# Padded lookup tables, two more of them looked up, ids spread by TensorE, and a last tile cut in two

## The chip, the cores and the metric

The kernel runs on one core of one Trainium2 chip. The metric is the device time of one execution in microseconds (us). Three runs of the kernel before gave 139.85, 140.27 and 140.37 us.

## The reference: what is computed

It is the interaction part and the top of a recommendation model, on 512 samples. Each sample has 26 ids, one into each of 26 embedding tables of 128 columns (16 tables have 1000 or 1250 rows, ten have 12,500 or 125,000), and a dense vector x of 128 numbers.

```
e[b, f] = tbl_f[ids[b, f]]                     # 26 rows of 128 for every sample
sd[b, f] = e[b, f] . x[b]                      # 26 products with x
pairs[b, (f, g)] = e[b, f] . e[b, g]  (f < g)  # 325 products of pairs
h = concat(x, sd, pairs, x)                    # 607 numbers
h = relu(h @ W_top1 + b_top1)                  # 512
h = relu(h @ W_top2 + b_top2)                  # 256
y = h @ W_top3                                 # 1
```

All data are 32-bit floats.

## The kernel before, in words

**Layout.** `feat` holds, for each sample, 27 columns (x and 26 features) of 128 partitions. One small matmul per sample of `feat` with itself gives all products; the layers then run on tiles of 128 samples, four of them. A feature gets into `feat` in one of two ways.

**Gathered** features: GpSimd issues one indirect DMA per feature and tile (`rows`, L306), and TensorE transposes the rows into the PSUM tile `turned` (L322), up to four features in a *turn*; ScalarE copies them into `feat` (L466).

**Looked up** features: the small table comes into SBUF whole (`tab`, L247), 125 rows to a chunk, 8 or 10 chunks. TensorE multiplies it by one-hot columns, which select the row (L338, a *look*). Six tables serve all 512 samples, four later ones only samples 256 to 511; the first two tiles gather these four, so there are 20 + 20 + 16 + 16 = 72 gathers. For a look three things are made:
- the ids, spread over 125 partitions by a DMA of their own for each table (`idl`, L242);
- the one-hots: VectorE compares ids with row numbers, three chunks an instruction (L542); ScalarE makes the last two chunks as relu(1 - (id - row)^2) (`distance` L452, `onehot` L458);
- the table in two parts that TensorE's fast 32-bit form takes: `high` is a rounding cast (ScalarE, L441) and `low` the rest (VectorE, L549). A look is one matmul per chunk and part, 16 or 20.

**Products and layers.** `gram` (L357) holds the products of 16 samples by four quarters of a tile, a *unit* of 64 matmuls on 32 columns of TensorE each; a tile has two units. VectorE picks the pairs that are wanted, each once, into 14 or 13 + 1 slots (L562, L565), and VectorE and ScalarE spread them into `prod` (L277). Then layer 1 (dense part L370, pairs L382, 4 blocks of k), relu (L487), layer 2 (L394), relu (L495), layer 3 (L404) and a copy of y (L500).

**Order.** One list of steps is written out by hand, and each engine takes its own part of every step in that order. `tab` has two buffers: SP asks for table e when `low` of table e - 2 is made. `onehot`, `high` and `low` have two as well, `turned` three banks. All DMAs but the gathers go through SP's queue.

## Time and profile before

| | |
|---|---|
| median of three runs | 140.27 us |
| span of the profiled execution, first to last instruction | 137.6 us |
| what the median has beyond that span | 2.67 us |
| busy: TensorE, ScalarE, VectorE, GpSimd | 96.6, 78.3, 61.4, 84.7 us |
| TensorE's granted clock, mean over the span | 0.938 of 2.4 GHz |
| bytes moved by SP's queue / by the gathers | 10.09 / 4.72 MB |

The profile shows one execution. Its execution as a whole has no time of its own in it; the runs' median stands for it. Busy time counts an instruction from start to end; two neighbours on ScalarE overlap a little, so a stretch of them is shorter than the sum of their durations. `PE` is TensorE's matmuls, `PEld` its weight loads, `POOL` GpSimd, `SPq` a DMA being issued. A 32-bit matmul that is not of the fast form is two records in the trace.

### The profile page before, as it was taken

How to read it: one execution, taken by the hardware profiler on the slowest of the kernel's cores; microseconds unless marked ns; L12 is line 12 of the kernel's file. 1: busy time of each engine (PE TensorE's matmuls, PEld its weight loads, DVE VectorE, ACT ScalarE, POOL GpSimd, SP SyncE). 2: the span in 40 equal slices, each digit the busy share in tenths (PEclk: the TensorE clock that was granted, in tenths of full speed). 3: DMA queues.
4: the chain of work that ended last, by engine and by line, in shares of the span. 5: the costliest groups of instructions: out<-in, count | busy, mean ns of one | idle time of the engine just before them, and what ended most of it. 6: DMA issues, size and time to landing. Idle time of an engine off the chain costs nothing.

```text
span 137.6 us, 3498 instructions
## 1 busy us (share of the span) xinstructions
PE 96.6 (70%) x1512; PEld 81.0 (59%) x1512; DVE 61.4 (45%) x102; ACT 78.3 (57%) x131; POOL 84.7 (62%) x81
## 2 busy tenths in 40 slices
PE   0002997308984089599579974999986879829994
PEld 0001775106763067487578864888975867829782
DVE  2182938284390845603698027995002710047000
ACT  4005459296941948936899514996540555475322
POOL 4797889788887788787878778788787300000000
PEclk9999999975899658999999999999999999995999
DMA  1654446544496444485444444120222100000000
GB/s 45 131 156 151 150 162 217 152 157 155 157 252 189 160 146 155 155 215 169 156 147 161 151 168 152 48 56 20 62 57 61 39 5 0 0 5 5 5 0 1
DMA packets 6649, 15.04 MB, mean 109 GB/s; under 512 B 2085, under 2 KB 2585, under 8 KB 6634
## 3 DMA queue, kind: packets, MB, share of 16 engines
q1 hardware_dynamic: 4330, 10.09, 22.1%
q0 software_dynamic: 2304, 4.72, 13.0%
q8 instruction: 12, 0.20, 0.6%
q14 instruction: 3, 0.02, 0.1%
HBM read 14.81 MB, written 0.00 MB: 108 GB/s over the span
## 4 chain that ended last, share of the span: by engine, by line
PE 43%; DMA 33%; issue 8%; ACT 7%; DVE 7%; SPq 1%; ACTq 0%
DMA tab<-in_tbl 33%; PE h1p L382 14%; PE gram L357 10%; PE turned L338 8%; PE h2p L394 4%; DVE prod L277 4%; PE turned L322 3%; ACT feat L466 2%; DVE low L549 2%; ACT high L441 2%; PE h2p L404 1%; PE h1p L370 1%; ACT distance L452 1%; PE turned L382 1%; ACT onehot L458 1%
## 5 line engine op out<-in xcount | busy, mean ns | idle before, releaser
L306 POOL DMA_INDIRECT rows<-in_tbl,ids_sb x72 | 83.8, 1163 | 22.9 <-issue 21.6
L338 PE MATMUL turned<-onehot,high 125*128 125x512 f32 (+1 forms) x88 | 23.6, 420 | 28.2 <-ACT feat L466 14.5
L338 PEld LDWEIGHTS turned<-onehot,high 125*128 125x128 f32 x88 | 16.6, 225 | 32.3 <-ACT feat L466 15.4
L542 DVE TENSOR_TENSOR onehot<-idl,rownr 125x1536 fp32r<-125x1536 int32 (+2 forms) x24 | 30.3, 1309 | 8.4 <-DMA idl<-in_ids_looked 8.3
L441 ACT CAST high<-tab 125x1024 fp32r<-125x1024 f32 (+1 forms) x10 | 11.3, 1134 | 25.0 <-DMA tab<-in_tbl 24.9
L549 DVE TENSOR_TENSOR low<-tab,high 125x1024 fp32r<-125x1024 f32 (+1 forms) x10 | 13.3, 1330 | 23.3 <-ACT high L441 23.3
L466 ACT COPY feat<-turned 128x512 f32<-128x512 f32 (+2 forms) x19 | 21.3, 1144 | 0.3 <-PE turned L322 0.3
L382 PE MATMUL h1p<-prod,wp 128*128 128x128 f32 (+1 forms) x120 | 19.8, 303 | 1.7 <-DVE prod L277 1.7
L382 PEld LDWEIGHTS h1p<-prod,wp 128*128 128x128 f32 (+1 forms) x120 | 16.2, 196 | 5.2 <-issue 2.3
L338 PE MATMUL turned<-onehot,low 125*128 125x512 f32 (+1 forms) x88 | 18.9, 361 | 0.0
L357 PE MATMUL gram<-feat 128*27 128x27 f32 x1024 | 13.1, 193 | 7.2 <-issue 5.5
L338 PEld LDWEIGHTS turned<-onehot,low 125*128 125x128 f32 x88 | 15.6, 207 | 2.7
L562 DVE COPY picked<-gram 128x224 f32<-128x224 f32 x8 | 3.1, 390 | 31.3 <-PE gram L357 31.3
L357 PEld LDWEIGHTS gram<-feat 128*27 128x27 f32 x1024 | 11.0, 104 | 9.5 <-issue 7.9
L277 ACT COPY prod<-picked 32x48 f32<-32x48 f32 (+3 forms) x30 | 7.6, 253 | 14.6 <-DVE picked L565 14.3
L473 ACT COPY feat<-turned 128x512 f32<-128x512 f32 (+1 forms) x10 | 10.4, 1036 | 4.3 <-PE turned L338 4.2
L322 PE MATMUL turned<-ident,rows 128*128 128x128 f32 x72 | 11.1, 277 | 1.9 <-issue 1.9
L452 ACT ACTIVATE distance<-idl,rownr_f 125x512 f32<-125x512 int32 (+1 forms) x20 | 11.6, 628 | 0.0
L277 DVE COPY prod<-picked 32x128 f32<-32x128 f32 (+3 forms) x50 | 10.7, 214 | 0.8
L322 PEld LDWEIGHTS turned<-ident,rows 128*128 128x128 f32 x72 | 8.3, 140 | 3.3 <-issue 2.1
L458 ACT ACTIVATE onehot<-distance,one 125x1024 fp32r<-125x1024 f32 (+1 forms) x10 | 9.8, 979 | 0.8
L487 ACT ACTIVATE h<-h1p,b1s 128x128 f32<-128x128 f32 x15 | 4.7, 361 | 8.2 <-PE h1p L382 8.2
(30 smaller groups left out, 45.0 us busy)
## 6 DMA issues: line engine op xcount, KB each, us to landing
tab<-in_tbl SPq DMA_DIRECT2D x6, 500.0 KB
tab<-in_tbl SPq DMA_DIRECT2D x4, 625.0 KB
idl<-in_ids_looked SPq DMA_DIRECT2D x6, 250.0 KB
rows<-in_tbl,ids_sb POOLq DMA_INDIRECT x72, 4.0
wp<-in_w_pairs SPq DMA_DIRECT2D x4, 256.0 KB, 10.0
wd<-in_w_dense SPq DMA_DIRECT2D x1, 512.0 KB, 14.0
w2s<-in_w SPq DMA_DIRECT2D x1, 512.0 KB
idl<-in_ids_looked SPq DMA_DIRECT2D x4, 125.0 KB
```

Source lines behind the costliest of these rows:

```text
L277: last = copy(prod[i * ROWS:(i + 1) * ROWS, 0:k, s0 + q0:s0 + q1], picked[j * ROWS:(j + 1) * ROWS, t % 2, i:SLOTS:QUAD, q0:q1])
L306: pool.indirect_dma_start(out=rows[:, t % 2, g, :], out_offset=None, in_=gathered[g], in_offset=bass.IndirectOffsetOnAxis(ap=ids_sb[:, t, ...
L322: last = nc.tensor.transpose(turned[:, n % TBANKS, i * P:(i + 1) * P], rows[:, t % 2, f - NFULL - 1, :], ident[:])
L338: last = nc.tensor.matmul(turned[:, n % TBANKS, looked_samples(e)], part[0:LP[e], e % 2, c, :], onehot[0:LP[e], e % 2, c, looked_samples(e ...
L357: last = nc.tensor.matmul(gram[j * ROWS:j * ROWS + C, n % GBANKS, q * C:(q + 1) * C], sample, sample, start=True, stop=True, tile_position ...
L382: last = nc.tensor.matmul(h1_tile(t, m), wp[0:K, k, cols], prod[0:K, k, samples], start=False, stop=(k == KT - 1), skip_group_check=True)
L441: nc.scalar.copy(high[0:LP[e], e % 2, 0:CH[e], :], tab[0:LP[e], e % 2, 0:CH[e], :]).then_inc(high_ready, 1)
L452: last = nc.scalar.activation(distance[0:LP[e], a, samples], idl[0:LP[e], e % 3, samples], ACT.Square, bias=rownr_f[CH[e]][0:LP[e], c:c + ...
L458: nc.scalar.activation(onehot[0:LP[e], e % 2, CH[e] - ACT_CHUNKS:CH[e], samples], distance[0:LP[e], :, samples], ACT.Relu, bias=one[0:LP[e ...
L466: nc.scalar.copy(feat[:, t * P:(t + 1) * P, f0:f0 + g].rearrange("p s f -> p f s"), turned[:, n % TBANKS, 0:g * P].rearrange("p (f s) -> p ...
L542: nc.vector.tensor_tensor(onehot[0:LP[e], e % 2, chunks, samples], of_samples, of_rows, ALU.is_equal).then_inc(onehot_ready, 1)
L549: nc.vector.tensor_tensor(low[used], tab[used], high[used].bitcast(F32), ALU.subtract).then_inc(low_ready, 1)
```

## The change

- **Tables.** Each looked-up table is padded with zero rows to 128 times 8 or 10, so that its load has 128 partitions; `tab` has three buffers; SP asks for table 2 when `high` of table 0 is made and for a later table e when `low` of e - 3 is made. Eight tables serve all samples (two of them of 10 chunks), four the later half: 12 looks, 18 + 18 + 14 gathers for the tiles of 128.
- **Ids.** All ids of the looked-up tables come in one DMA of 32 rows, on ScalarE's queue. TensorE spreads those of table e over 128 partitions by a matmul with a selecting weight, into the PSUM bank `idp`, and once more into `h2p` where ScalarE has a share. VectorE's compare reads `idp`, in two instructions a table; ScalarE's distance reads `h2p`. The ids of table e are spread only when the one-hots of e - 1 are made. ScalarE makes two chunks of the first eight tables and none of the last four.
- **Pairs.** `feat` is 32 wide: five features stand in it twice. With that 12 slots and three extra cells hold every pair, picked by three instructions a unit and not two, and layer 1 has three blocks of k and not four.
- **Tiles.** 128, 128, 128, 64, 64. In the tiles of 64 one gather brings two features (7 gathers a tile), out of one joined table; VectorE adds each table's first row to the ids (`bases`), and the first such gather waits for that. Their layers 1 and 2 run as four matmuls on 32 columns of TensorE each.
- **Order.** TensorE, ScalarE and VectorE have a list each. Ten idle transposes (`fill`) stand ahead of the first looks. `turned` has two banks, `picked` three buffers, `h1` and `h2` two.

```diff
+LOOKED = [3, 6, 13, 17, 19, 25, 0, 1]
+LOOKED_LATE = [4, 7, 10, 11]
+PLACES = LOOKED + LOOKED_LATE + [f for f in range(26) if f not in LOOKED + LOOKED_LATE]
+LATE = 256
+TILES = [128, 128, 128, 64, 64]
...
+        ("fill", 4), ("ids", 0), ("fill", 6), ("ids", 1), ("look", 0), ("ids", 2), ("look", 1),
+        ("turn", 0, 0), ("ids", 3), ("look", 2), ("ids", 4), ("look", 3), ("turn", 0, 1), ("ids", 5),
...
+        ("onehot", 10, 1), ("pick", 2), ("twice", 2), ("onehot", 11, 0), ("low", 10), ("onehot", 11, 1),
+        ("low", 11), ("twice", 3), ("pick", 3), ("spread", 1), ("bases",), ("pick", 4), ("pick", 5),
+        ("spread", 2), ("pick", 6), ("spread", 3), ("pick", 7), ("spread", 4),
...
-        feat = sb("feat", [P, B, C])
-        picked = sb("picked", [P, 2, SLOTS, QS])
+        ids_sb = sb("ids_sb", [P, NCOL], I32)
+        base_sb = sb("base_sb", [P, max(sum(len(g) for g in GATHERS[MIXED:]), 1)], I32)
+        rows = sb("rows", [P, 2, NROWS, D])
+        feat = sb("feat", [P, B, ROWS])
+        picked = sb("picked", [P, PICKS, SLOTS, max(QS)])
...
-            def load_table(e):
-                if e >= 3:
-                    sp.wait_ge(onehot_ready, dve_builds(e - 2))
-                    sp.wait_ge(distance_ready, e - 2)
-                samples = looked_samples(e)
-                sp.dma_start(idl[0:LP[e], e % 3, samples],
-                             ids_looked[e:e + 1, samples].to_broadcast([LP[e], B - samples.start])
-                             ).then_inc(idl_in[e], 16)
-                if e >= 2:
-                    sp.wait_ge(low_ready, e - 1)
-                sp.dma_start(tab[0:LP[e], e % 2, 0:CH[e]],
-                             looked[e].rearrange("(p c) d -> p c d", c=CH[e])).then_inc(tab_in[e], 16)
             sp.dma_start(ids_sb[:], ids).then_inc(ids_in, 16)
             for e in range(NLOOK):
-                load_table(e)
-                if e == 1:
+                if e >= TABS:
+                    sp.wait_ge(low_ready, e - TABS + 1)
+                elif e == 2:
+                    sp.wait_ge(high_ready, 1)
+                sp.dma_start(tab[:, e % TABS, 0:CH[e]], looked[e]).then_inc(tab_in[e], 16)
...
+                    if t == MIXED and k == 0:
+                        pool.wait_ge(bases_added, 1)
+                    for i in group:
+                        column = COLUMN[t] + i
+                        table = gathered[GATHERS[t][i][0] - len(LOOKED) - 1] if t < MIXED else all_gathered
...
+            def spread_ids(e):
+                if e:
+                    pe.wait_ge(onehot_ready, onehots_until(e - 1, len(PIECES[e - 1]) - 1))
+                    if ACT_CHUNKS[e - 1]:
+                        pe.wait_ge(distance_ready, act_onehots_until(e - 1))
+                samples = looked_samples(e)
+                ones_at_e = selector[:, e:e + 1].to_broadcast([P, P])
+                if ACT_CHUNKS[e]:
+                    nc.tensor.matmul(h2p[:, samples], ones_at_e, idr[:, samples], start=True, stop=True)
+                nc.tensor.matmul(idp[:, samples], ones_at_e, idr[:, samples], start=True, stop=True
+                                 ).then_inc(idp_ready, 1)
...
+            def column_groups(t):
+                width = ROWS if TILES[t] < P else P
+                return [slice(c, c + width) for c in range(0, P, width)]
+            def position(columns):
+                return {} if columns == slice(0, P) else {"tile_position": (0, columns.start)}
...
-                        K = ROWS * min(QUAD, SLOTS - QUAD * k)
-                        last = nc.tensor.matmul(h1_tile(t, m), wp[0:K, k, cols], prod[0:K, k, samples],
-                                                start=False, stop=(k == KT - 1), skip_group_check=True)
+                        for columns in column_groups(t):
+                            weights = wp[:, k, m * P + columns.start:m * P + columns.stop]
+                            last = nc.tensor.matmul(h1_part(t, m)[columns, :], weights, prod[:, k, tile_samples(t)],
+                                                    start=False, stop=(k == KT - 1), skip_group_check=True,
+                                                    **position(columns))
...
+            def measure_distance(e):
+                if act_onehots_until(e) > 1:
+                    act.wait_ge(onehot_act, act_onehots_until(e) - 1)
+                act.wait_ge(idp_ready, e + 1)
                 samples = looked_samples(e)
-                for a in range(ACT_CHUNKS):
-                    c = CH[e] - ACT_CHUNKS + a
-                    last = nc.scalar.activation(distance[0:LP[e], a, samples], idl[0:LP[e], e % 3, samples],
-                                                ACT.Square, bias=rownr_f[CH[e]][0:LP[e], c:c + 1], scale=-1.0)
...
+                samples, piece = looked_samples(e), PIECES[e][nr]
+                shape = [P, piece.stop - piece.start, B - samples.start]
+                numbers = rownr[:, ROWNR_AT[CH[e]] + piece.start:ROWNR_AT[CH[e]] + piece.stop]
+                of_samples = idp[:, samples].rearrange("p (o s) -> p o s", o=1).to_broadcast(shape)
...
+                nc.vector.tensor_copy(to, products[:, 1:2 * SLOTS:2, :]).then_inc(odd_picked, 1)
+                dve.wait_ge(odd_picked, unit + 1)
+                nc.vector.copy_predicated(to, mask[:, 0:SLOTS], products[:, 0:2 * SLOTS:2, :]).then_inc(even_picked, 1)
+                dve.wait_ge(even_picked, unit + 1)
+                nc.vector.copy_predicated(to[:, EXTRA_AT:EXTRA_AT + EXTRA], mask[:, SLOTS:],
+                                          products[:, 2 * SLOTS:C, :]).then_inc(unit_picked, 1)
```

The rows below show the order in which instructions stand on an engine, with the semaphores that each waits for.

**TensorE at the first tables.** Before, a look (`turned<-onehot`) follows on a turn and waits for one-hots, `high` and `low`:
```order
L338 MATMUL turned<-onehot,high 128x512 [waits onehot_ready,high_ready,ident_ready]
L338 MATMUL turned<-onehot,high 128x512 x2
L338 MATMUL turned<-onehot,high 128x512 [waits onehot_ready]
L338 MATMUL turned<-onehot,high 128x512 x2
L338 MATMUL turned<-onehot,high 128x512 [waits onehot_ready_act]
L338 MATMUL turned<-onehot,high 128x512
L338 MATMUL turned<-onehot,low 128x512 [waits low_ready]
L338 MATMUL turned<-onehot,low 128x512 x7
L322 MATMUL turned<-ident,rows 128x128 [waits rows_in_0_0]
```
Now the spread of the next table's ids (`h2p`, `idp`) stands ahead of each look, and waits for the one-hots of the look behind it:
```order
L387 MATMUL h2p<-idr,selector 128x512 [waits distance_ready,onehot_ready]
L388 MATMUL idp<-idr,selector 128x512
L411 MATMUL turned<-onehot,high 128x512 [waits onehot_ready,high_ready]
L411 MATMUL turned<-onehot,high 128x512 x2
L411 MATMUL turned<-onehot,high 128x512 [waits onehot_ready]
L411 MATMUL turned<-onehot,high 128x512 x2
L411 MATMUL turned<-onehot,high 128x512 [waits onehot_act]
L411 MATMUL turned<-onehot,high 128x512
L411 MATMUL turned<-onehot,low 128x512 [waits low_ready]
L411 MATMUL turned<-onehot,low 128x512 x7
```
A look can't begin on the first pieces of its one-hots any more: all of VectorE's and both distances are done when the ids ahead of it are spread.

**VectorE after its last table.** Before, the products of tile 2 follow at once on the last `low`, and then those of the last tile:
```order
L549 TENSOR_TENSOR low<-tab,high 125x1280 [waits high_ready]
L562 COPY picked<-gram 128x14x16 [waits gram_done,prod_ready_dve,prod_ready]
L565 COPY_PREDICATED picked<-first,gram 128x13x16 [waits second_picked]
L562 COPY picked<-gram 128x14x16 [waits gram_done]
L565 COPY_PREDICATED picked<-first,gram 128x13x16 [waits second_picked]
L277 COPY prod<-picked 32x4x32 [waits unit_picked]
```
Now the second copies of features (L653), the last pick and the spread of tile 1 stand there, and behind them the sum of ids and bases (`ids_sb<-ids_sb,base_sb`), ahead of the picks of tile 2:
```order
L646 TENSOR_TENSOR low<-tab,high 128x256 [waits high_ready]
L646 TENSOR_TENSOR low<-tab,high 128x256 x4
L653 COPY feat<-feat 128x128x5 [waits feat_ready]
L665 COPY picked<-gram 128x12x16 [waits gram_done]
L667 COPY_PREDICATED picked<-first,gram 128x12x16 [waits odd_picked]
L669 COPY_PREDICATED picked<-first,gram 128x3x16 [waits even_picked]
L339 COPY prod<-picked 32x3x32 [waits unit_picked]
L339 COPY prod<-picked 32x3x32 x7
L697 ISA ids_sb<-ids_sb,base_sb 128x28 [waits ids_in,bases_in]
L665 COPY picked<-gram 128x12x16 [waits gram_done]
```
The sum is thus behind all 12 tables on VectorE.

**GpSimd's last gathers.** Before, the last tile's wait for room alone:
```order
L306 DMA rows<-in_tbl,ids_sb 128x128 [waits turn_done]
L306 DMA rows<-in_tbl,ids_sb 128x128 x3
L306 DMA rows<-in_tbl,ids_sb 128x128 [waits turn_done]
L306 DMA rows<-in_tbl,ids_sb 128x128 x2
L306 DMA rows<-in_tbl,ids_sb 128x128 [waits turn_done]
```
Now the 14 gathers of the two tiles of 64 stand behind that sum too:
```order
L366 DMA rows<-in_all_gathered,ids_sb 128x128 [waits bases_added,turn_done]
L366 DMA rows<-in_all_gathered,ids_sb 128x128 x3
L366 DMA rows<-in_all_gathered,ids_sb 128x128 [waits turn_done]
L366 DMA rows<-in_all_gathered,ids_sb 128x128 x2
L366 DMA rows<-in_all_gathered,ids_sb 128x128 [waits turn_done]
L366 DMA rows<-in_all_gathered,ids_sb 128x128 x3
```
GpSimd has nothing else to do while the first of them waits.

## Rows read from the trace of the kernel before

**Rows 1.** The page: busy us and shares; 40 slices, granted clock in tenths.
```profile
PE 96.6 (70%) x1512; PEld 81.0 (59%) x1512; DVE 61.4 (45%) x102; ACT 78.3 (57%) x131; POOL 84.7 (62%) x81
...
PEclk9999999975899658999999999999999999995999
```

**Rows 2.** Chain that ended last, 0 to 62 us: shares; a link: start, us, what.
```profile
by line: DMA tab<-in_tbl 72.3%; PE turned L338 6.3%; DVE low L549 4.0%; ACT high L441 3.4%; issue 2.3%; ACT distance L452 2.2%; ACT onehot L458 1.9%; ACT feat L466 1.7%; PE turned L322 1.4%; PE h1p L370 1.3%; SPq L242 1.1%; SPq L250 0.6%; S
...
20.95 12.87 DMA tab<-in_tbl
```

**Rows 3.** Chain from 56 to 138 us: shares of it by engine and line.
```profile
by line: PE h1p L382 23.5%; PE gram L357 16.1%; PE turned L338 13.8%; issue 11.6%; PE h2p L394 7.3%; DVE prod L277 6.3%; PE turned L322 4.5%; ACT feat L466 3.8%; PE h2p L404 2.4%; PE h1p L370 2.2%; PE turned L382 1.6%; PE turned L394 1.1%; 
```

**Rows 4.** Waits of SP's queue: who for whom, us in total, times, longest.
```profile
SPq L247 <- DVE low L549: 51.0, 8, 8.7
```

**Rows 5.** The page's DMA queues: packets, MB, share of 16 engines' span.
```profile
q1 hardware_dynamic: 4330, 10.09, 22.1%
```

**Rows 6.** Timeline 0 to 25 us: start, us, engine line op, idle before.
```profile
11.88 1.04 ACT L441 CAST high<-tab 125x1024 fp32r<-125x1024 f32 x1 [9.55 <-DMA tab<-in_tbl]
...
13.02 3.75 PE L338 MATMUL turned<-onehot,high 125*128 125x512 f32 x8 [13.02 <-ACT high L441]
```

**Rows 7.** Timeline of ScalarE, 33 to 40 us.
```profile
33.84 1.04 ACT L441 CAST high<-tab 125x1024 fp32r<-125x1024 f32 x1 [1.21 <-DMA tab<-in_tbl]
34.80 1.33 ACT L452 ACTIVATE distance<-idl,rownr_f 125x512 f32<-125x512 int32 x2
36.22 1.15 ACT L458 ACTIVATE onehot<-distance,one 125x1024 fp32r<-125x1024 f32 x1
37.28 1.16 ACT L466 COPY feat<-turned 128x512 f32<-128x512 f32 x1
38.19 1.29 ACT L473 COPY feat<-turned 128x512 f32<-128x512 f32 x1
```

**Rows 8.** Groups by shape: count, busy us, mean ns of one, idle before.
```profile
L542 DVE TENSOR_TENSOR onehot<-idl,rownr 125x1536 fp32r<-125x1536 int32 x12 | 20.5, 1753 | 6.8 <-DMA idl<-in_ids_looked 6.8
...
L549 DVE TENSOR_TENSOR low<-tab,high 125x1280 fp32r<-125x1280 f32 x4 | 5.9, 1487 | 5.6 <-ACT high L441 5.6
...
L277 DVE COPY prod<-picked 32x96 f32<-32x96 f32 x18 | 4.0, 224 | 0.2
...
L562 DVE COPY picked<-gram 128x224 f32<-128x224 f32 x8 | 3.1, 390 | 31.3 <-PE gram L357 31.3
```

**Rows 9.** GpSimd's gathers (tile `rows`): ns min/median/max; us to landing.
```profile
L306 POOL DMA_INDIRECT rows<-in_tbl,ids_sb x72: 940/947/2306, 2.8 to 107.2; - x72
...
DMA to landing us min/median/max: 2.5/4.0/6.9
```

**Rows 10.** Timeline of TensorE, four stretches: 36, 60, 71 and 117 us on.
```profile
38.49 2.11 PE L338 MATMUL turned<-onehot,high 125*128 125x512 f32 x8 [0.57 <-ACT feat L466]
...
42.27 0.60 PE L322 MATMUL turned<-ident,rows 128*128 128x128 f32 x4
...
61.14 1.06 PE L370 MATMUL h1p<-xT,wd 128*128 128x128 f32 x8
62.12 2.05 PE L357 MATMUL gram<-feat 128*27 128x27 f32 x145
...
71.47 5.16 PE L382 MATMUL h1p<-prod,wp 128*128 128x128 f32 x32 [0.72 <-DVE prod L277]
...
77.05 1.95 PE L394 MATMUL h2p<-h,w2s 128*128 128x128 f32 x16
...
81.44 1.65 PE L357 MATMUL gram<-feat 128*27 128x27 f32 x127 [0.54 <-issue]
...
122.97 0.91 PE L357 MATMUL gram<-feat 128*27 128x27 f32 x85 [2.49 <-issue]
```

**Rows 11.** Timeline 135 to 137 us, all engines.
```profile
134.98 0.37 ACT L495 ACTIVATE h<-turned,b2s 128x128 f32<-128x128 f32 x1 [0.47 <-PE turned L394]
...
136.09 0.24 SPq L268 DMA_DIRECT2D out<-y  x1
```

More of the change, by code:

```diff
@@ L124, in interaction_tower @@
-    turns = [("turn", t, k) for t in range(TILES) for k in range(len(GROUPS[t]))]
-    order = START + [step for turn in turns for step in [turn, *AFTER.get(turn[1:], [])]]
-    passes = [step for step in order if step[0] in ("turn", "look")]
-    pass_nr = {step: n for n, step in enumerate(passes)}
-    assert [step for step in passes if step[0] == "look"] == [("look", e) for e in range(NLOOK)]
+    DVE_SHARE = [8] * LAST + [9]
+    CH = [table.shape[1] for table in looked]
+    ACT_CHUNKS = [2, 2, 2, 2, 2, 2, 2, 2, 0, 0, 0, 0]
@@ new lines, in interaction_tower @@
+    passes = [step for step in PE_ORDER if step[0] in ("turn", "look")]
+    pass_nr = {step: n for n, step in enumerate(passes)}
+    copied = [("look" if step[0] == "looked" else "turn", *step[1:]) for step in ACT_ORDER
+              if step[0] in ("looked", "turned")]
+    assert copied == passes
+    act_spreads = [step for step in ACT_ORDER if step[0] == "spread"]
+    dve_spreads = [step for step in DVE_ORDER if step[0] == "spread"]
+    onehot_nr = {step[1:]: n for n, step in enumerate(s for s in DVE_ORDER if s[0] == "onehot")}
@@ L131, in interaction_tower, with spreads_until @@
+    def spreads_until(spreads, t):
+        return sum(step[1] <= t for step in spreads)
     with ExitStack() as ctx:
@@ L568, in pick_tile @@
-            def pick_tile(t):
-                for units, share in zip(together(t), DVE_SHARE[t]):
-                    for u in units:
-                        pick(t, u)
-                    dve.wait_ge(unit_picked, t * UNITS + units.stop)
-                    last = spread(nc.vector.tensor_copy, t, SPREAD[:share], units)
-                last.then_inc(prod_ready_dve, 1)
-            nc.vector.memset(gram[:], 0.0).then_inc(gram_zero, 1)
-            dve.wait_ge(rownr_ready, len(rownr))
-            for what, *at in order:
-                if what == "build":
+                for c in range(0, CH[e], LOW_CHUNKS):
+                    chunks = slice(c, c + LOW_CHUNKS)
+                    last = nc.vector.tensor_tensor(low[:, e % 2, chunks], tab[:, e % TABS, chunks],
+                                                   high[:, e % 2, chunks].bitcast(F32), ALU.subtract)
@@ L587, in _ @@
                     if at == [0]:
                         dve.wait_ge(first_in, 16)
-                        dve.wait_ge(gram_zero, 1)
-                    pick_tile(*at)
-_LOOKED = [3, 6, 13, 17, 19, 25]
-_LOOKED_LATE = [0, 1, 4, 7]
-_PLACES = _LOOKED + _LOOKED_LATE + [f for f in range(26) if f not in _LOOKED + _LOOKED_LATE]
+                    pick(*at)
+                elif what == "spread":
+                    spread_tile(*at)
 def kernel(**inputs):
@@ L609 @@
     F = ids.shape[1]
-    NL = len(_LOOKED)
     H1, H2 = W2.shape
-    place = [0] + [_PLACES.index(f) + 1 for f in range(F)]
-    slots, first_rows = slots_of(F + 1)
-    at, row = [], D
+    tables = [_np.asarray(inputs[f"tbl_{f}"]) for f in range(F)]
+    place = [0] + [PLACES.index(f) + 1 for f in range(F)]
+    cells = cells_of_pairs(F + 1)
+    w_pairs = _np.zeros((P, SLOTS // QUAD, H1), W1.dtype)
+    first = _np.zeros((QUAD, ROWS, SLOTS + EXTRA), _np.int32)
+    row = D
     for a in range(F):
@@ L629, with parts @@
-    for c, rows in enumerate(first_rows):
-        first[:, list(rows), c] = 1
+            r, slot, column = cells[tuple(sorted((place[a], place[b])))]
+            w_pairs[ROWS * (slot % QUAD) + r, slot // QUAD] = W1[row]
+            if column == 2 * slot:
+                first[:, r, slot] = 1
+            elif column >= 2 * SLOTS:
+                first[:, r, SLOTS + column - 2 * SLOTS] = 1
+            row += 1
+    def parts(f):
+        chunks = -(-tables[f].shape[0] // P)
+        whole = _np.zeros((P * chunks, D), tables[f].dtype)
+        whole[:tables[f].shape[0]] = tables[f]
+        return whole.reshape(P, chunks, D)
```

561 lines of the change are left out of this document (329 added, 232 removed), and 3 rows, old and new, of the table ACT_ORDER.

## The prediction

> **What bounds the kernel now.** The first view is the page's busy times: TensorE is busy 96.6 of 137.6 us, ScalarE 78.3, GpSimd 84.7, so no engine is full, and TensorE's clock falls in the second quarter of the span [rows 1]. The second is the chain of waits, cut in two. Up to 62 us, 72.3% of it is the load of a table; one link of 12.87 us is shown [rows 2]. After 56 us the load is gone from it: layer 1, products and looks share it, all on TensorE, with 11.6% of "issue", in which the profile shows nothing that was waited for [rows 3]. So before about 60 us tables bound the kernel, after it TensorE with gaps.
>
> SP's queue says why the loads come late: it waits 51.0 us in all, 8 times, for `low` of the table two before [rows 4]. With two buffers a load starts only when that table is used up, and then takes 12.87 us, against 5.64 us in which ScalarE does all it has for one table and one turn (33.84 to 39.48) [rows 7].
>
> **The loads.** SP's queue moved 10.09 MB in 22.1% of 16 engines' 137.6 us, which is 20.7 KB per us for an engine that is at work [rows 5]. If the 512 KB of a padded table go over all 16, that is 1.6 us plus a start; at worst 12.87 us stay. I take about 4 us. A load is now asked for when `low` three tables earlier is made, some 15 us before its cast, so even 12.87 us would be hidden from the third table on; the first two have no such cover, and there the old row is a cast that starts at 11.88 us [rows 6]. The ids cost one DMA of 64 KB in place of ten of 125 or 250 KB. The weights' loads stand behind tables 3 to 5, wanted 30 us later.
>
> The Trainium skill, "DMA: Bandwidth & Descriptors", on why a DMA increments its semaphore by 16, says that a copy runs on the largest number of engines up to 16 that divides its outer dimension: 5 for 125 partitions, 16 for 128. By it and the rate above, an estimate of 4.9 us for 512 KB on five engines. No row here shows engines apart; the rival on loads below goes without the rule.
>
> **From the start to the last full table: ScalarE.** Its list is now the longest of the three per table. GpSimd begins its first gather 2.8 us in, when the other ids are there [rows 9]; with a VectorE copy and two matmuls of 512 columns at the first look's pace (0.47 us each in 3.75 for eight [rows 6], against 0.24 later [rows 10]; the page's clock row reads full there, the durations say half), the first ids stand in PSUM at about 4.4 us. For one full table ScalarE needs 5.64 - 0.91 (start of the turn's copy to the next, 37.28 to 38.19) = 4.73 us [rows 7]; eight are 37.8. Two of them have casts a quarter longer, 0.5. The turns up to tile 1's first are five of 0.91 and a half one, 5.2; x's copy 1.2, and the first late cast 1.2. Waits: 0.7 for table 1's ids and 3.0 for the first look, at that slow pace as before [rows 6], since TensorE idles most of the time ahead of it and ten idle transposes are under 2 us of work. Sum: 4.4 + 37.8 + 0.5 + 5.2 + 1.2 + 1.2 + 3.7 = 54.0 us, when the eighth look is copied.
>
> Do the others keep that pace? TensorE: 16 matmuls in 3.78 us (38.49 to 42.27) [rows 10], two spreads of ids 0.5, a turn 0.35: 4.6. VectorE: two compares of 1.71 (1.753 with 0.04 of overlap) [rows 8] and four pieces of `low` of 0.38, 4.9. Both are under 5.64, but by less than 1.1 us, and the three are tied: ids wait for the last compare, the compare for the ids, the look for all. That is the second rival. Reading ids from PSUM and not SBUF I price at nothing: the pick reads PSUM at 390 ns for 224 elements, 1.04 ns each and 0.16, and the compare of 1536 at 1753 ns is the same line [rows 8].
>
> **From there to VectorE's last table: VectorE.** From about 53.5 us, when the ids of table 9 are spread behind the eighth look, it has in order: compares of tables 9, 10, 11 at 2.9 (1280 elements twice, 1.487 less overlap) 8.7; `low` of 8 to 11 in fives of 0.38, 7.6; four picks of 0.36 + 0.36 + 0.2 and two waits between, 1.0 each, 4.0; two spreads of 8 copies at 224 ns, 3.6; two copies of doubled features, 1.0; the sum of bases, 0.2 [rows 8]. That is 25.1, with 0.4 for waits 25.5, so the bases are ready at 79.0 us. ScalarE has about 20 us of work beside that and TensorE about 21, both covered. The third pick instruction is in this sum (8 x 0.2 = 1.6 over the kernel, dearer than the old pick by half that, since the first two are shorter).
>
> **What the new wait costs.** GpSimd needs 0.94 + 0.30 = 1.25 us a gather [rows 9]. The first 50, at that or up to the mean of 1.48, are issued by 65 to 77 us; then it stands until 79.0 for the bases, with 14 gathers behind. These take 14 x 1.25 = 17.5, and a gather lands 2.5 us after its issue at best, 4.0 at the median. The turns of tiles 3 and 4 wait for them, and all of TensorE's list stands behind each turn. By the sum below, TensorE wants the seventh of them at 89; it lands between 89.0 and 90.5. The later ones I find 0 to 2 us late as well. I take 2.0 in all (0 to 5).
>
> **From 79 us to the end: TensorE.** Layer 2 three times 1.95, 5.9; layer 1 of tiles 1 and 2, 24 records of 5.16/32 us, 3.85 each, 7.7; four units of products at 1.65, 6.6; dense parts 3.3 (1.06 for a whole one); fourteen transposes 1.3; layer 3 four times 0.5, 2.0 [rows 10]; the last relu to y, 1.1 [rows 11]. New are the tiles of 64 by column groups: 96 records of layer 1 and 64 of layer 2 each. The nearest row is the products, 1.65 us for 127 records of 27 columns, 13 ns; for 64 columns 13 to 31 ns, so 1.25 to 2.95 for a layer 1 and 0.85 to 2.0 for a layer 2. I take 2.5 and 1.6, near the upper end, as 64 columns must pass: 8.2. Sum 36.1; 79.0 + 36.1 + 2.0 = 117.1. Then the gaps: before, one product unit of each tile met an "issue" gap of up to 2.49 us [rows 10]; the instructions that run fast, two records a matmul, are now more in the last 12 us, but units stand apart from each other. I take 2.5 (0 to 6): 119.6. From the copy of y to the span's end 1.5 (136.09 to 137.6) [rows 11]: 121.1; and 2.67 beyond the span, as the median of the runs has now: 123.8, so **124 us**.
>
> TensorE changes between whole-array and 32-column matmuls more often now. Where it does before, the products start at 62.12, while the dense part's eight records still run to 62.20 [rows 10]: no price to be seen. The Trainium skill, "TensorEngine Tiling (Array Packing)", key properties, says that a change of the tiling mode drains the engine. The trace doesn't bear that out as a visible gap; some 25 changes at the 0.2 us of a record would add 5 us, inside the range.
>
> **Rivals.**
> - *Nothing late at the end.* Gathers land at 2.5 us, column groups cost their lower price, no gap: 124 - 2.0 - 2.5 - 4.0 = 115.5. For it: units stand apart. Against: fast instructions crowd the tail.
> - *Lockstep.* With one PSUM bank of ids, a table's compare, spread of ids and look follow each other more than they overlap. At 1 us more a table, 12 tables give 136. For it: margins of 0.7 to 1.0 us. Against: two buffers of all else.
> - *The loads are no faster*, so that padding does not do what it says: the first two casts wait until about 11.9 and 18.6 us, as now [rows 6], 4 to 9 us late; the rest is hidden: 130.
> - *Slower.* `feat` is 32 wide, so ScalarE's scattered copies step by 128 bytes, not 108. A copy of 512 to `feat` takes 1.29 us, where 1024 elements in a row take 1.04 [rows 7]: scattered elements cost some 2.2 ns, near twice a dense one. Whether a round step is dearer still, no row shows. If it doubles again, the 7,400 scattered elements of the first part add 16 us, the later ones about 7, as VectorE covers some: 147. Slower begins at about 1.7 times. Against: 27 is scattered already. By the Trainium skill, "SBUF — State Buffer", on Door 1, the DMA port swizzle, each access that leaves a 16-byte line pays; both steps leave it each time, so by that rule nothing changes, and that is where I put most of the chance.
>
> **How the numbers follow.** The forecast 124 (119 to 129) has 0.52; nothing late, 111 to 119, 0.21; lockstep, 129 to 137, 0.17; loads no faster 0.04; slower than 140.97 0.05; within 0.5% of 140.27, 0.01. A measurement of this kernel can't tell less than about 0.5% from no change. The range 115 to 135 leaves out the lower third of the second case, the end of the third and the slower one, 0.15. Faster by more than 0.5%: 0.94.
>
> **What would show it.** The chain up to 54 us names ScalarE or the round of ids, not `tab`; table casts after the second wait for no DMA; the eighth look is copied near 54 us, the bases are added near 79. GpSimd stands still ahead of its 51st gather, and turns of tile 3 wait for gathers. TensorE's idle time before 54 us is under 15 us, and its clock is full from about 15 us on. A copy to `feat` of 512 elements stays near 1.2 us. Wrong: casts that still wait 10 us, compares over 1.8 us for 1536 elements, layer 1 of a tile of 64 over 3 us, or a GpSimd that never waits.

## The result, and the profile after

| | before | after |
|---|---|---|
| median of four runs | 140.32 us (139.85 to 140.38) | 118.85 us (118.0 to 119.32) |
| span of the profiled execution | 137.6 us | 116.9 us |
| time of the profiled execution beyond its span | 2.67 us, from the median | 1.85 us |

The ratio is 0.848, with a 95% interval of 0.843 to 0.852. The time lies inside the range of 115 to 135 us, 5.2 us under the forecast of 124. It falls just below that case's own 119 to 129, at the top of the 111 to 119 of the rival *nothing late at the end*.

The page of the kernel after: busy times, granted clock by slice, and the chain that ended last by engine. It answers to [rows 1 to 3]. The second fence is the same chain before.

```profile
PE 99.9 (85%) x1834; PEld 85.4 (73%) x1834; DVE 78.7 (67%) x155; ACT 78.1 (67%) x143; POOL 65.0 (56%) x72
...
PEclk9999999999999999999985999999999999999999
...
PE 43%; ACT 19%; issue 12%; POOL 10%; DVE 8%; DMA 4%; POOLq 1%; ACTq 0%
```

```profile
PE 43%; DMA 33%; issue 8%; ACT 7%; DVE 7%; SPq 1%; ACTq 0%
```

TensorE's busy time has hardly changed (96.6 us before); the span around it is 20.7 us shorter. DMA was 33% of the whole chain before, nearly all of it ahead of 62 us [rows 2], and is 4% now. Why, the table's own view says (instructions that write or read `tab`; durations in ns, min/median/max).

```profile
L316 SPq DMA_DIRECT2D tab<-in_parts x12: 327/328/424, 1.2 to 57.9; - x12
L538 ACT CAST high<-tab x12: 1027/1169/1374, 8.3 to 71.1; 128x1024 fp32r<-128x1024 f32 x6, 128x1280 fp32r<-128x1280 f32 x6
its engine sat idle before it (us, times) until:
  ACT high L538: 1.4, 1
...
DMA to landing us min/median/max: 3.7/4.4/6.1
```

A load takes 4.4 us at the median where the chain of before showed one of 12.87 [rows 2], and under "its engine sat idle" stands no DMA: no cast waits for a table (VectorE waits 1.4 us for the first cast). SP's queue still waits 40.0 us for `low` (51.0 before [rows 4]), and nobody waits for SP.

The stretch from 20 to 42 us shows what is full in the first part in its place, before and then after. The columns are its length, the busy us (and instructions) of TensorE's matmuls, its weight loads, VectorE, ScalarE and GpSimd, then the granted clock, the DMA share and GB/s.

```profile
20.00:42.00 22.00, 14.17 (x56) 10.82 (x55) 13.56 (x9) 15.33 (x17) 18.35 (x13) 0.84 0.60 185
20.00:42.00 22.00, 19.81 (x96) 16.08 (x97) 21.05 (x27) 21.81 (x28) 17.12 (x17) 1.00 0.68 212
```

ScalarE is now busy 21.81 of 22 us and VectorE 21.05. The last full table is copied here, in ScalarE's timeline; the sum said 54.0 us.

```profile
51.77 1.04 ACT L571 COPY feat<-turned 128x512 f32<-128x512 f32 x1 [2.48 <-PE turned L411]
```

GpSimd's timeline, the last gather by table, then the first and the last from the joined table:

```profile
68.12 0.94 POOL L366 DMA_INDIRECT rows<-in_tbl,ids_sb  x1 [0.30 <-issue]
81.66 0.94 POOL L366 DMA_INDIRECT rows<-in_all_gathered,ids_sb  x1 [12.60 <-DVE ids_sb L697]
...
97.89 0.94 POOL L366 DMA_INDIRECT rows<-in_all_gathered,ids_sb  x1 [0.30 <-issue]
```

GpSimd stands 12.60 us for the bases. TensorE's timeline shows what that costs, and the terms of the sum for the end (it answers to [rows 10]).

```profile
60.46 2.47 PE L411 MATMUL turned<-onehot,high 128*128 128x256 f32 x10 [1.87 <-issue]
62.73 1.86 PE L411 MATMUL turned<-onehot,low 128*128 128x256 f32 x10
64.43 1.36 PE L411 MATMUL turned<-onehot,high 128*128 128x256 f32 x10
...
82.05 2.84 PE L460 MATMUL h1p<-prod,wp 128*128 128x128 f32 x24
...
89.06 0.66 PE L396 MATMUL turned<-ident,rows 128*128 128x128 f32 x4 [2.40 <-DMA rows<-in_all_gathered,ids_sb]
...
91.67 0.55 PE L396 MATMUL turned<-ident,rows 128*128 128x128 f32 x3 [0.54 <-DMA rows<-in_all_gathered,ids_sb]
...
96.76 0.66 PE L396 MATMUL turned<-ident,rows 128*128 128x128 f32 x4 [0.80 <-DMA rows<-in_all_gathered,ids_sb]
...
105.70 1.55 PE L460 MATMUL h1p<-prod,wp 128*32 128x64 f32 x96
```

Four of the five turns of the tiles of 64 wait for their rows: 2.40, 0.54, 0.80 and (not shown) 0.20 us, 3.9 in all. Layer 1 of a tile of 128 takes 2.84 us, of a tile of 64 by column groups 1.55. And the longest gap that is put down to "issue" is 1.87 us; the records behind it run at nearly half their pace for 3.4 us, where the clock row has its 8 and 5.

### The profile page after: what moved, and what is told of

Same layout as the page of the kernel before. It is cut to its first block, busy times and chain, and to the rows that moved or that the text cites. A ratio compares the mean times of both kernels' runs of the same rounds, so it can differ in the third digit from the quotient of the medians.

```text
span 116.9 us, 4199 instructions
## 1 busy us (share of the span) xinstructions
PE 99.9 (85%) x1834; PEld 85.4 (73%) x1834; DVE 78.7 (67%) x155; ACT 78.1 (67%) x143; POOL 65.0 (56%) x72
## 4 chain that ended last, share of the span: by engine, by line
PE 43%; ACT 19%; issue 12%; POOL 10%; DVE 8%; DMA 4%; POOLq 1%; ACTq 0%
PE turned L411 21%; POOL rows L366 10%; PE gram L437 5%; ACT distance L547 5%; PE h1p L460 5%; ACT onehot L556 4%; PE turned L396 4%; ACT feat L571 3%; DVE low L646 3%; ACT feat L564 3%; DMA rows<-in_all_gathered,ids_sb 3%; PE h2p L480 3%; ACT high L538 3%; DVE onehot L638 2%; DMA idl<-in_ids_looked 2%
## 5 line engine op out<-in xcount | busy, mean ns | idle before, releaser
L366 POOL DMA_INDIRECT rows<-in_tbl,ids_sb x50 | 50.9, 1018 | 16.7 <-issue 14.6
L638 DVE TENSOR_TENSOR onehot<-idp,rownr 128x1536 fp32r<-128x1536 f32 (+2 forms) x24 | 41.1, 1750 | 5.3 <-PE idp L388 2.8
L411 PE MATMUL turned<-onehot,high 128*128 128x512 f32 (+1 forms) x108 | 25.6, 387 | 3.3 <-issue 1.9
L411 PEld LDWEIGHTS turned<-onehot,high 128*128 128x128 f32 x108 | 19.4, 211 | 7.6 <-issue 2.0
L564 ACT COPY feat<-turned 128x512 f32<-128x512 f32 (+3 forms) x19 | 17.6, 958 | 8.7 <-PE turned L396 8.7
L411 PE MATMUL turned<-onehot,low 128*128 128x512 f32 (+1 forms) x108 | 22.7, 356 | 0.0
L366 POOL DMA_INDIRECT rows<-in_all_gathered,ids_sb x14 | 13.2, 944 | 16.6 <-DVE ids_sb L697 12.6
L411 PEld LDWEIGHTS turned<-onehot,low 128*128 128x128 f32 x108 | 18.5, 198 | 2.8
L646 DVE TENSOR_TENSOR low<-tab,high 128x256 fp32r<-128x256 f32 x54 | 19.1, 419 | 1.5 <-ACT high L538 1.4
L538 ACT CAST high<-tab 128x1024 fp32r<-128x1024 f32 (+1 forms) x12 | 14.1, 1172 | 0.0
```

The costliest lines, as they stand in the source:

```text
L366: pool.indirect_dma_start(out=rows[:, HALF[t], SLOT0[t] + i, :], out_offset=None, in_=table, in_offset=bass.IndirectOffsetOnAxis(ap=ids_sb ...
L411: last = nc.tensor.matmul(turned[:, n % TBANKS, looked_samples(e)], part[:, e % 2, c, :], onehot[:, e % 2, c, looked_samples(e)], start=(p ...
L538: nc.scalar.copy(high[:, e % 2, 0:CH[e], :], tab[:, e % TABS, 0:CH[e], :]).then_inc(high_ready, 1)
L564: nc.scalar.copy(feat[:, tile_samples(t), f0:f1].rearrange("p s f -> p f s"), turned[:, n % TBANKS, 0:len(group) * P].rearrange("p (f s) - ...
L638: nc.vector.tensor_tensor(onehot[:, e % 2, piece, samples], of_samples, of_rows, ALU.is_equal).then_inc(onehot_ready, 1)
L646: last = nc.vector.tensor_tensor(low[:, e % 2, chunks], tab[:, e % TABS, chunks], high[:, e % 2, chunks].bitcast(F32), ALU.subtract)
```

## The experiments

Times are medians of six runs. They were taken in three groups, each on a chip of its own, and "before" ran beside each group at 139.6 to 139.9 us. Intervals are those of the ratio to before. The kernel with early bases ran in two of them and differs by 0.7 us, so a difference of that size between groups says nothing.

### Parts of the change on the kernel before

The control is the changed kernel again.

Expected:

> The changed kernel again, as the control of this group: 118.9 us (118.0 to 119.4), as it took when it was first timed.

Measured: 118.0 us, ratio 0.845 (0.839 to 0.851).

**Padding alone, on the kernel before.** `parts_f` is table f with zero rows added, so that `LP` is 128. The ids' broadcasts and the looks then run on 128 partitions too.

```diff
-    tables = [aps[f"tbl_{f}"] for f in _PLACES]
-    looked, gathered = tables[:NL + len(_LOOKED_LATE)], tables[NL:]
+    looked = [aps[f"parts_{f}"] for f in _PLACES[:NL + len(_LOOKED_LATE)]]
+    gathered = [aps[f"tbl_{f}"] for f in _PLACES[NL:]]
```

Expected:

> The kernel before with one part of the change: its ten looked-up tables are padded to 128 rows a chunk, so the loads, the ids' broadcasts and the looks run on 128 partitions. Theory (the load was the first part's bound, and the 128 shortens it): landing 4 to 6 us in place of 12.9, the load leaves the chain of waits, ScalarE's 5.64 us a table takes its place, and the time falls from 140.3 to 128 us (124 to 132). Rival (two buffers keep the load on the chain, whatever it takes): 133 to 137 us. Rival (the padding does nothing): 140 us.

Measured: 131.62 us, ratio 0.940 (0.931 to 0.948), at the upper edge of the first theory's range. The load did what the first theory says, 4.2 us to landing at the median, and one cast waits for it, 4.9 us, where seven waited 24.9 us before. But the table of waits (who for whom, us in total, times, longest) has a new first entry for TensorE:

```profile
PE turned L322 <- DMA rows<-in_tbl,ids_sb: 14.3, 5, 5.0
```

GpSimd is busy 83.1 us with 72 gathers at 1154 ns, 28% of the chain, and TensorE waits for gathered rows. So padding alone is worth 8.2 us on the kernel before; behind it GpSimd's list is the next bound, and the change shortens that list as well, to 64 gathers at 1002 ns.

**The padding taken back for the load alone, in the changed kernel.** The data are the same; a load is two DMAs.

```diff
-                sp.dma_start(tab[:, e % TABS, 0:CH[e]], looked[e]).then_inc(tab_in[e], 16)
+                sp.dma_start(tab[0:125, e % TABS, 0:CH[e]], looked[e][0:125]).then_inc(tab_in[e], 16)
+                sp.dma_start(tab[125:P, e % TABS, 0:CH[e]], looked[e][125:P]).then_inc(tab_in[e], 16)
```

Expected:

> Each table of 128 partitions is loaded by two DMAs, partitions 0 to 124 and 125 to 127; nothing else differs. Theory (what shortened the load is the 128 in the outermost dimension of the copy): landing goes back to 9 to 13 us from 4.4, the first two casts wait until about 12 and 14 us, the loads from table 4 on wait too, and the time is 124 us (121 to 129). Rival (what shortened it is the third buffer and the lighter traffic of ids): landing stays at 4 to 6 us, the twelve small extra DMAs cost SP's queue 0.4 us each beside other work, and the time is 119 to 120 us.

Measured: 132.77 us, ratio 0.952 (0.944 to 0.959): 14.8 us more than the control, and above the theory's range. From the chain of waits (start, us, what) and from the page's DMA rows:

```profile
2.22 11.20 DMA tab<-in_parts
...
31.87 16.76 DMA tab<-in_parts
...
52.03 16.14 DMA tab<-in_parts
```

```profile
DMA  1366958745754444444443330000011212100000
```

The load is back on the chain with 11 to 17 us, and from the thirteenth slice to the twenty-fourth (38 to 77 us) the DMA engines are 0.3 to 0.5 busy in the mean, gathers among it, while tables are waited for. Three partitions fewer in the copy do that, with the bytes unchanged. By the rule of the Trainium skill, "DMA: Bandwidth & Descriptors", on why a DMA increments its semaphore by 16, 125 partitions would run on five engines. The trace is in line with it: five of 16 is 0.31, and two tables of 500 KB on five at the 20.7 KB per us of [rows 5] are an estimate of 9.7 us beside the 11.20. No run shows the engines one by one. Not all of the 14.8 us need be the load's own: SP's issuing is 13% of this chain, with one issue of 4.0 us for a DMA of three partitions, at 31.87, where a load's issue takes 0.33 to 0.42 in the changed kernel. No run splits the two.

What the theory missed is that the third buffer does not hide such a load: casts wait 15.0 us for tables in seven waits, spread over the kernel, and the bases come later, so that GpSimd stands 25.6 us for them in place of 12.6.

### The bases

```diff
-        ("onehot", 4, 0), ("onehot", 4, 1), ("dense_weight",), ("low", 4), ("onehot", 5, 0), ("onehot", 5, 1),
+        ("onehot", 4, 0), ("onehot", 4, 1), ("dense_weight",), ("bases",), ("low", 4), ("onehot", 5, 0), ("onehot", 5, 1),
...
-        ("low", 11), ("twice", 3), ("pick", 3), ("spread", 1), ("bases",), ("pick", 4), ("pick", 5),
+        ("low", 11), ("twice", 3), ("pick", 3), ("spread", 1), ("pick", 4), ("pick", 5),
```

Expected:

> VectorE adds the bases of the last 14 gathers behind the sum of the dense weights, at about 30 us and not at 80.7. Theory (GpSimd's standing reaches TensorE): the 12.6 us of standing go, the last gather is issued near 87 us instead of 97.9, the four waits of TensorE for gathered rows (2.40 + 0.54 + 0.80 + 0.20 = 3.9 us) go, and the time falls to 115.0 us (114.3 to 116.0). Rival (picks, spreads and layers of the last tiles fill the same time, so the waits only change their name): 117.5 to 119 us, with TensorE waiting for VectorE's or ScalarE's copies in place of the rows.

Measured: 114.27 us, ratio 0.820 (0.814 to 0.825), as the theory said, at the lower edge of its range. GpSimd's timeline, around the place where it stood:

```profile
66.92 0.94 POOL L366 DMA_INDIRECT rows<-in_tbl,ids_sb  x1 [0.31 <-issue]
68.17 0.94 POOL L366 DMA_INDIRECT rows<-in_all_gathered,ids_sb  x1 [0.31 <-issue]
...
84.74 0.94 POOL L366 DMA_INDIRECT rows<-in_all_gathered,ids_sb  x1 [0.30 <-issue]
```

In the table of TensorE's waits no row of gathered data is left. The late bases cost 3.7 us, the 3.9 of the four waits. A second group, on another chip, had this kernel as its control.

Expected:

> The changed kernel with early bases once more, as the control of this group: 114.3 us (112.5 to 114.5).

Measured: 113.59 us, ratio 0.813 (0.808 to 0.817).

### Layer 1 and the tiles of 64

**The kernel before, with whole blocks of 128 rows in layer 1.**

```diff
-                        K = ROWS * min(QUAD, SLOTS - QUAD * k)
+                        K = P
...
+            nc.vector.memset(prod[ROWS * (SLOTS % QUAD):P, KT - 1, :], 0.0).then_inc(gram_zero, 1)
```

Expected:

> The kernel before with its last block of layer 1's rows, 64 of them, padded with zeros to 128 rows (weights and products), and nothing else. Theory (the alternation of records of 64 rows and of 128 rows is what makes a record 0.161 us on average there and 0.118 in the changed kernel): layer 1 of a tile falls from 5.16 to 3.85 us, 5.2 us over four tiles, of which most are on the path: 135.5 us (134.5 to 137.5) against 139.9. Rival (the records were slow for another reason, so more rows change nothing or cost more): layer 1 stays at 5.1 us and the time at 140.

Measured: 135.40 us, ratio 0.972 (0.965 to 0.979). TensorE's timeline of this kernel, layer 1 of the first two tiles; the row of before is 5.16 us for the same 32 records [rows 10].

```profile
71.26 3.81 PE L382 MATMUL h1p<-prod,wp 128*128 128x128 f32 x32 [0.88 <-DVE prod L277]
87.66 3.74 PE L382 MATMUL h1p<-prod,wp 128*128 128x128 f32 x32
```

More rows cost less time: 0.118 us a record and not 0.161, 1.35 us a tile. The eight records of 64 rows among 24 of 128 were the price. Their starts in the trace of before tell whether the record or the change costs. Records of one kind start 0.11 us apart. The two of 64 rows start 0.205 and 0.213 us behind the record ahead of each (72.30 and 72.51 us), and the two of 128 rows that follow are just as late, 0.202 and 0.213 us (72.72 and 72.93); the next one is at 0.11 again. So 64 rows are no dearer than 128, and each change between the two costs 0.19 us, spread over two records; the seven changes inside the 32 records make 1.35 us. The Trainium skill, "TensorEngine Tiling (Array Packing)", key properties, says that a change of the tiling mode drains the engine; the trace agrees here.

**The changed kernel without column groups.**

```diff
-                width = ROWS if TILES[t] < P else P
+                width = P
```

Expected:

> The changed kernel with layers 1 and 2 of the two tiles of 64 samples on whole 128-column matmuls in place of groups of 32 columns: 24 and 16 records a tile in place of 96 and 64. Theory (a whole record of 64 samples costs nearly what one of 128 does, as the dense part's 0.103 us against 0.111 shows): layer 1 of such a tile 2.5 us in place of 1.55, layer 2 1.7 in place of 0.95, in all 3.4 us more on TensorE, and 121.3 us (120.5 to 122.5) against the control's 118.0. Rival (a record of half the samples costs half): layer 1 1.4 us, and 118 us.

Measured: 121.77 us, ratio 0.873 (0.867 to 0.878), 3.8 us above the control, which ran in the first group. TensorE's timeline, layer 1 of the first tile of 64 and layer 2 of the last:

```profile
105.25 2.84 PE L460 MATMUL h1p<-prod,wp 128*128 128x64 f32 x24
...
113.96 1.95 PE L480 MATMUL h2p<-h,w2s 128*128 128x64 f32 x16
```

64 samples cost on a whole array just what 128 cost, 2.84 and 1.95 us; four times as many records in groups of 32 columns take 1.55, and about 1.05. A record of a group takes 16 ns (1.55 us by 96), four of them 65 ns where a whole one takes 118. The products, with 27 columns, go at 14 (1.83 us for 128 records in the changed kernel): 27 or 64 columns make little difference here.

**Four tiles of 128**, with the last tile's steps written out anew.

```diff
-    TILES = [128, 128, 128, 64, 64]
+    TILES = [128, 128, 128, 128]
```

Expected:

> The changed kernel on four tiles of 128 samples in place of 128, 128, 128, 64, 64, the order of the last tile written anew; GpSimd's last 14 gathers are by table again and wait for no bases, so it is held against the kernel with early bases, 114.3 us, not against the control. Theory (the split shortens the end, where nothing lies beside the last tile): behind the last product unit TensorE waits some 3 us for picks and 16 spreads, and layers 1 and 2 of 128 samples take 2.84 + 1.95 us in place of 1.55 + 0.95, with less beside them: 118.5 us (116.5 to 121). Rival (the split's two lots of dense parts, layer 3 and relus cost as much as they hide): 114 to 115 us.

Measured: 118.33 us at the median, and no ratio, since the six executions fall in two sets: 115.0 and 116.41 us with the granted clock full (1.0 in the mean), and four of 118.09 to 119.22 us with 0.971. The split with early bases took 112.57 and 112.34 us in its executions at a clock of 1.0, so like against like the four tiles are 2.4 to 4.1 us longer. So the split seems to pay, by less than the medians (114.27 and 113.59) say; with two executions of four tiles, on another chip, it has no interval, and the cause that I gave is half shown. TensorE's timeline of the end of the execution of 116.41 us, its four waits:

```profile
93.20 1.60 PE L458 MATMUL h1p<-prod,wp 128*128 128x128 f32 x12 [0.94 <-ACT prod L337]
...
97.23 1.26 PE L435 MATMUL gram<-feat 128*32 128x27 f32 x126 [0.87 <-ACT feat L562]
...
100.92 1.26 PE L435 MATMUL gram<-feat 128*32 128x27 f32 x125 [1.19 <-issue]
...
104.48 0.38 PE L447 MATMUL idp<-xT,wd 128*128 128x128 f32 x2 [1.89 <-issue]
```

Copies are waited for 1.8 us; the other two waits, 1.19 and 1.89 us, name nothing that the engine needed (the last section comes back to them).

### The first part: which engine

**One chunk of one-hots on ScalarE in place of two**, with early bases.

```diff
-    ACT_CHUNKS = [2, 2, 2, 2, 2, 2, 2, 2, 0, 0, 0, 0]
+    ACT_CHUNKS = [1, 1, 1, 1, 1, 1, 1, 1, 0, 0, 0, 0]
```

Expected:

> Early bases, and ScalarE makes one of the eight chunks of each of the first eight tables' one-hots in place of two; VectorE makes seven in place of six. Per table that takes some 1.2 us from ScalarE (0.63 + 0.58) and gives VectorE 0.57 (3.42 x 7/6). Theory (after the first table or two both engines are full up to 42 us, VectorE 21.05 and ScalarE 21.8 of 22 us between 20 and 42): VectorE is longer by 8 x 0.57 = 4.6 us, and the time is 117.5 us (116 to 119). Rival (ScalarE alone sets the first part, as the prediction's sum has it): it gets shorter, by up to 4 us: 110 to 113 us.

Measured: 115.17 us, ratio 0.823 (0.819 to 0.828), 1.6 us above its control of 113.59, and between the two forecasts. The stretch from 20 to 42 us of this kernel:

```profile
20.00:42.00 22.00, 19.52 (x91) 15.21 (x92) 22.00 (x26) 16.77 (x20) 17.01 (x17) 1.00 0.64 202
```

ScalarE gave up 5 us of work in this stretch and nothing was won: VectorE is now busy all of it. The rival, ScalarE alone, falls. The theory's size falls too: VectorE's busy time in the whole span grew by 3.5 us (82.5 against 79.0), of which its idle time took up half.

**A dummy activation ahead of the first ids**, which takes the load of ScalarE's function table (1.28 us at 4.68 us in the timeline) into a wait.

```diff
+            nc.scalar.activation(warm[:], one[:], ACT.Square, bias=rownr_f[:, 0:1], scale=-1.0)
             for what, *at in ACT_ORDER:
```

Expected:

> Early bases, and ScalarE's first activation a dummy one of one element ahead of the first ids, so that the 1.28 us of its table load lie in a wait. Theory (ScalarE's list sets the first 41 us, from the first ids at 4.6 us on): everything up to there moves ahead by 1.28 us, and the time is 113.0 us (112.3 to 113.5). Rival (VectorE's compares, which start at 4.6 us in either case, and the casts set it as much): 114.3 us, as with early bases alone.

Measured: 112.62 us, ratio 0.808 (0.803 to 0.814). The median alone, on another chip than either run of early bases, would speak for the theory; the trace doesn't. The first cast is done 1.3 us sooner, and then ScalarE waits 1.41 us for the ids of table 1, which stand behind VectorE's compare; the seventh look starts at 41.87 us where it started at 42.03 with early bases alone. The run below settles it.

### The gap ahead of the ninth look

```diff
-        ("turn", 1, 3), ("gram", 1), ("turn", 1, 4), ("ids", 10), ("look", 8), ("look", 9),
+        ("turn", 1, 3), ("turn", 1, 4), ("ids", 10), ("look", 8), ("gram", 1), ("look", 9),
```

Expected, with early bases:

> Early bases, and the second unit of products is moved behind the ninth look, so that the look runs while TensorE now waits 1.7 to 1.9 us ahead of it, at 58.8 to 60.4 us. Theory (the wait and the clock that falls to 0.5 behind it in some executions are on the path): the ninth look starts near 57.5 us and not at 60.4, all behind it moves 1 to 1.7 us ahead, and the time is 112.6 us (111.5 to 113.3). Rival (VectorE's picks and compares behind it come no sooner, or the gap appears ahead of the products instead): 114 us.

And with the dummy besides:

> Early bases, the second unit of products behind the ninth look, and ScalarE's dummy activation. In the trace with early bases and the dummy the seventh look starts at 41.87 us in place of 42.03, so the dummy gains 0.2 us at most: 112.4 us (111.3 to 113.2), the same as without the dummy within what can be told. Rival (the 1.6 us by which the run with the dummy was shorter, on another chip, are the dummy's): 111 us, over 1 us below the kernel without it.

Measured: 111.61 us, ratio 0.799 (0.795 to 0.803), and 111.46 us, ratio 0.799 (0.795 to 0.802). The move is worth 2.0 us against the 113.59 of the control; the dummy nothing, as the rival of its own run had it. The profiled execution of the first took 113.77 us, 2.2 above its median, so the row is that of the second, TensorE's ninth look; in the control the same look began at 60.25 us, behind 1.58 us of "issue", and its first half took 2.25.

```profile
57.00 1.47 PE L412 MATMUL turned<-onehot,high 128*128 128x256 f32 x10 [0.29 <-ACT feat L565]
```

The granted clock is 1.0 in the mean in all twelve executions of the two, and was so in one of the control's six. These two are the fastest versions of the study, 28 us under the kernel before and 6.5 under the changed one.

## Why the prediction was right, and where it was off

**The loads** fell as predicted, 4.4 us for "about 4", and the padded and the split load show from both sides that the 128 partitions do it. One sentence was wrong: that even a load of 12.87 us would be hidden from the third table on. Loads of 11 to 17 us stayed on the chain all the way to 68 us. The rival's 130 us was near the 132.8 measured by luck, with its wait in the wrong place: I had priced the first two casts alone.

**ScalarE as the bound of the first part** was half of it. The sum's 54.0 us for the eighth look's copy came out at 52.8 (one of its terms is added wrongly: five and a half turns at 0.91 us are 5.0, not 5.2). But ScalarE and VectorE are full together, and the run with a share moved shows that ScalarE alone is not the limit; at the very start VectorE's compares are. The rival *lockstep* was this tie, at a price of about nothing: the ids, compares and looks wait for each other, and yet the compares of tables 1 to 3 begin 4.67 us apart (10.74, 15.41 and 20.08 us), where 4.9 was VectorE's sum for a table; those of the next three follow 5.0 to 5.6 us apart, with one wait of 0.80 among them. Of the signs that the prediction lists, one failed here: the clock was not full all the way from 15 us on.

**VectorE to the bases:** 79.0 us predicted, 80.9 measured (80.71 and 0.17 for the sum). That they are so near is in part luck. VectorE began table 9 at 51.89 us, 1.6 sooner than the 53.5 of the sum, and then stood idle 5.1 us in four waits where the sum had 0.4. The gap and the slow ninth look ahead of it, 1.87 us and about 1.6 us more for its 20 records, are in that.

**The new wait** was the right mechanism, priced at 2.0 us in a range of 0 to 5: 3.9 in the trace, 3.7 by removal. It is dearer because the bases came 1.9 us later, the first gather started 0.8 us behind the sum, and TensorE, faster than in my sum, came for the rows sooner.

**TensorE to the end** holds the step that was mis-sized. From the last look to the store of y the sum had 40.6 us (36.1, 2.0 for gathers, 2.5 for gaps); the trace has 35.7, from 79.6 to 115.3.

| term | predicted | measured |
|---|---|---|
| layer 1 of tiles 1 and 2 | 7.7 | 5.7 |
| layers 1 and 2 of the tiles of 64 | 8.2 | about 5.1 |
| late gathers | 2.0 | 3.9 |
| gaps | 2.5 | 0.6 |

For layer 1 I divided the old row, 5.16 us for 32 records, by its count. The row mixed records of 64 and of 128 rows, and the change takes the former away: 0.161 against 0.118 us. For the column groups I chose near the upper end because "64 columns must pass"; 16 ns a record is near the lower end, the 13 ns of the products' row. The rest is the 2.67 us beyond the span, which measured 1.85. It was no property of the kernel: I had taken the median of the runs less the span of another execution, and in the executions of the kernel before for which both are on record it is 1.8 to 1.9 us as well. These errors all have one sign, and the late gathers go against them, so the time fell between the forecast and the rival *nothing late at the end* (115.5). That rival's premise on the gathers was false, and its column price nearly right.

**The wider steps in `feat`** cost nothing: a copy of 512 took 1.04 to 1.19 us at 128 bytes a step, and 1.16 and 1.29 at 108 [rows 7]. The rival on the slower side falls.

**The sentence on the price of a mode change** fell. I overlooked the rows of 64 in layer 1 of the kernel before, where 1.35 us a tile were to be had. And where I did look, the reading was too coarse: the first product starts 0.205 us behind the last record of the dense part (62.12 and 61.92 us in the trace of before), where whole records start 0.11 us apart.

Together: on the kernel before, padding alone is worth 8.2 us and whole blocks of rows 4.2. In the changed kernel column groups are worth 3.8 and late bases cost 3.7; the split of the last tile, without the late bases, some 2 to 4. That these parts add up isn't shown: taken back in the changed kernel, the load's shape costs 14.8 us and not 8.2. If they do, about 9 of the 21.5 are left, for the shorter list of gathers, the two more tables looked up, the one DMA of ids, the lists by engine and the idle turns; no run took these apart.

## What to carry to other kernels

A load that is late by a factor of three for its bytes is a matter of its shape before it is one of buffers: here a third buffer did not hide it, and three partitions of zeros took it off the path. A small instruction that others wait for belongs where its inputs land, not where its result's reader stands in a list. And a duration is carried over from a row of one shape: a mean over two shapes hid both a cost in the old kernel and the gain of removing it.

## What the runs showed of the hardware

- **Most gaps of "issue" on TensorE end 1.2 to 1.7 us behind a packet of the instruction queue.** The page lists that queue: 14 packets of 16 KB here, 12 before. In the fourteen profiles TensorE has 65 such gaps after 40 us. 53 of them end 1.20 to 1.67 us after a packet of this queue has landed: the 1.87 us at 60.46 after the one that landed at 58.86, the 2.49 us at 122.97 of before [rows 10] after 121.40. With 11 to 13 landings in the 68 to 96 us that are counted, some five of 65 would do so by chance (an estimate). Eleven of the other twelve are one gap of 0.6 us ahead of the first product unit. Products and column groups are records of 10 to 16 ns and use up instructions fastest. That the fetch of instructions makes the gap is inferred from these times; no run changed the fetch.
- **The granted clock fell to its lower level, 1.2 GHz, right behind that gap**, from 60.5 to 63.9 us: ten records of 256 columns took 2.47 us and then 1.36. With an idle time of 1.68 us ahead of the same look in the first run with early bases, and of 1.73 in the run with the dummy, it didn't fall; in the second with early bases, with 1.58, it did (2.25 us for ten). So the length of the idle time alone doesn't tell.
- **A change between 64-row and 128-row matmuls cost 0.19 us**, by the starts of single records, and seven of them 1.35 us a tile; computing on 64 rows of zeros cost nothing (0.118 us a record with 128 rows throughout).
